# A graph layer with a sorted edge list: self adds by batches, one branch around the unused chunks, one reciprocal an edge, and a window of its own for each tile of edges

**Profile.** How to read it: one execution, slowest core, us unless ns; L and a number is a source line. 1 busy time by engine, 2 the same in 40 slices (tenths; PEclk the granted TensorE clock), 3 DMA queues, 4 the chain that set the end, 5 groups by cost and what they waited for, 6 DMA issues and landing times.

```text
span 729.4 us, 9057 instructions
## 1 busy us (share of the span) xinstructions
PE 445.9 (61%) x2256; PEld 355.3 (49%) x2256; DVE 523.0 (72%) x1351; ACT 203.5 (28%) x478; POOL 359.8 (49%) x341
## 2 busy tenths in 40 slices
PE   0733454554226931777876768687777767886485
PEld 0422343434113931655654556565455555665485
DVE  7968878796988114777777777777858777767435
ACT  4311122322061510233333332333332332222100
POOL 4007888888888720445455444445453544444000
PEclk9996567776555875989798998979986987679888
DMA  9950011111010120111111111111111111111024
GB/s 214 338 113 7 20 34 33 19 34 33 18 36 17 32 43 7 33 32 35 34 38 38 34 34 31 32 34 38 31 43 30 39 33 33 32 30 30 2 54 127
DMA packets 38948, 34.55 MB, mean 47 GB/s; under 512 B 15517, under 2 KB 34563, under 8 KB 38513
## 3 DMA queue, kind: packets, MB, share of 16 engines
q0 software_dynamic: 9472, 13.52, 7.9%
q1 hardware_dynamic: 22396, 13.96, 7.8%
q10 hardware_dynamic: 7020, 6.35, 2.7%
HBM read 23.32 MB, written 10.43 MB: 46 GB/s over the span
## 4 chain that ended last, share of the span: by engine, by line
PE 40%; DVE 30%; issue 17%; ACT 9%; DVEq 4%; POOL 0%; ACTq 0%; POOLq 0%
PE ps L1281 12%; PE ps L1270 6%; PE ps L1264 5%; DVE work L788 4%; ACT work L611 4%; PE ps L1261 4%; PE ps L1357 3%; PE ps L1185 3%; DVEq L1082 3%; ACT work L626 2%; DVE work L970 2%; PE ps L1224 2%; DVE big L784 2%; DVE big L984 2%; DVE big L789 2%
## 5 line engine op out<-in xcount | busy, mean ns | idle before, releaser
L448 POOL DMA_INDIRECT hT<-l_tab,src_g x200 | 201.0, 1005 | 234.3 <-DVE src_g L891 178.3
L1281 PE MATMUL ps<-work 128*128 128x144 f32 x800 | 151.7, 345 | 64.5 <-DVE cnt L975 41.9
L453 POOL DMA_INDIRECT rec_st<-rec_tab,ids x96 | 151.5, 1578 | 73.8 <-DVE ids L841 44.8
L1281 PEld LDWEIGHTS ps<-work 128*128 128x128 f32 x800 | 132.5, 235 | 71.8 <-issue 52.0
L984 DVE TENSOR_TENSOR big<-big,ps 128x432 f32 x100 | 60.3, 603 | 49.8 <-PE ps L1284 43.8
L1270 PE MATMUL ps<-w,work 128*128 128x256 f32 x200 | 70.4, 513 | 17.2 <-ACT work L628 17.2
L1270 PEld LDWEIGHTS ps<-w,work 128*128 128x128 f32 x200 | 48.5, 254 | 51.7 <-ACT work L628 43.3
L1224 PE MATMUL ps<-wl,hT 128*128 128x128 f32 x98 | 26.4, 363 | 68.8 <-DVE base L722 68.8
L611 ACT ACTIVATE work<-hT,recw 128x128 f32<-128x128 f32 x200 | 60.9, 389 | 24.7 <-DVEq L1070 15.0
L1224 PEld LDWEIGHTS ps<-wl,hT 128*128 128x128 f32 x98 | 20.6, 261 | 70.4 <-DVE base L722 70.4
L620 ACT ACTIVATE sinv<-frac 128x64 f32<-128x64 f32 x25 | 6.4, 256 | 170.4 <-DVE frac L903 170.4
(11 more groups left out here) (198 smaller groups left out, 803.7 us busy)
## 6 DMA issues: line engine op xcount, KB each, us to landing
hT<-l_tab,src_g POOLq DMA_INDIRECT x200, 2.5
base<-in_x SPq DMA_DIRECT2D x4, 768.0 KB, 13.2
l_tab<-lsb ACTq DMA_DIRECT2D x12, 256.0 KB, 2.3
rec_tab<-big ACTq DMA_DIRECT2D x1, 2716.0 KB
out_x<-base SPq DMA_DIRECT2D x6, 448.0 KB
rec_st<-rec_tab,ids POOLq DMA_INDIRECT x96, 2.4
work<-in_edge_attr SPq DMA_DIRECT2D x1, 1442.0 KB
big<-in_edge_attr SPq DMA_DIRECT2D x1, 1358.0 KB
```

Source lines behind the costliest of these rows:

```text
L448: po.indirect_dma_start(gath[:, s, t, :], None, l1_tab, bass.IndirectOffsetOnAxis(src_g[:, s, t:t + 1], 0)).then_inc(s_gat[s], 16)
L453: po.indirect_dma_start(rec_st[:, g, REC * t:REC * t + REC], None, rec_tab, bass.IndirectOffsetOnAxis(ids[:, G * g + t:G * g + t + 1], 0)) ...
L1281: mm(ps_s[q % 2][:, c, :], msg[:, 2 * q + t, P * c:P * (c + 1)], hot[:, s, 2 * q + t, :], start=(t == 0), stop=(t == 1))
```

**Old kernel.**

| What | Value |
|---|---|
| Median of three runs | 735.73 us |
| Profiled execution, its span | 731.35 us, 729.4 us |
| Granted TensorE clock, mean of the span | 0.786 |
| Busy: PE, DVE, POOL, ACT | 445.9, 523.0, 359.8, 203.5 us |
| Self adds (L722, 128x128, 49 of them), busy, idle before them | 16.4, 24.2 us |
| Indirect DMAs of records (L453), 96, mean of one | 1578 ns |
| Pair sums (L1281, 128x144 f32, 8 passes a pair) | 1.24 us a pair at 453.14 us |
| Adds to `agg` (L984, 128x432), 100, mean of one | 603 ns |
| First and last add to `agg` | 292.5 and 691.1 us |

**Reference program.**

```python
h = relu(layernorm(x))                                   # (6250, 128)
fd = d[:, None] * freqs                                  # freqs: (1..8) * pi / 6
rbf = where(abs(fd) < 1e-6, 1, sin(fd) / fd)
rbf = (d <= 6) * 0.5 * (cos(pi * d / 6) + 1) * rbf
w = silu(silu(rbf @ fc_w1 / sqrt(8)) @ fc_w2 / 8) @ fc_w3 / 8     # 128 weights an edge
sc = fctp(h, sc_w);  l1 = fctp(h, lin1_w)                # two linear maps of each node
msg = combine(l1[src], w, edge_attr)                     # (edges, 256)
agg = segment_sum(msg, dst) / max(segment_sum(1, dst), 1)
out = x + sc + tanh(agg_s @ alpha_w * a) * fctp(agg, lin2_w)
```

**Change tried.** Five parts. (1) The two linear maps of a block come from one matmul with 256 columns; ScalarE scales both, and VectorE adds the self term for four blocks at a time. (2) The `If`s of the chunks are nested, so that the first empty one skips the others, and the three largest lengths of the edge loop sit in one outer `If`. (3) The distance gets one reciprocal an edge; the frequencies go into the weights `w1`, and the selects for small values fall away. (4) A window begins at the destination of the tile's first slot, read by a matmul with a one-hot row, instead of at a minimum found by transposes and reductions. (5) Each tile has a window of 80 destinations of its own instead of one of 144 for a pair: 8 sums, 8 register loads and 8 adds a group instead of 4.

```diff
-WIN = 144
+WIN = 80
...
+            with engine.If(loops_n >= MANY):
+                for length in TURNS:
+                    if length >= MANY:
+                        some(length)
...
+        def each_chunk(engine, groups, first_of, chunks, work):
+            def chunk(c):
+                if c < chunks:
+                    with engine.If(groups > first_of(c)):
+                        work(c)
+                        chunk(c + 1)
+            chunk(1)
...
                 def add_self(batches=1):
-                    for b in range(lo, hi):
-                        dve.wait_ge(s_selfp, b + 1)
-                        v.scalar_tensor_tensor(out=base[:, b, :], in0=ps_self[b % 2], scalar=a_norm[:, b:b + 1], in1=base[:, b, :],
-                                               op0=ALU.mult, op1=ALU.add).then_inc(s_base, 1)
+                    for B in range(added[0], added[0] + batches):
+                        lo, hi = XB * B, min(XB * B + XB, NBLK)
+                        dve.wait_ge(s_lsb, hi)
+                        v.tensor_tensor(base[:, lo:hi, :], base[:, lo:hi, :], lss[:, B % 2, 0:hi - lo, C:2 * C], ALU.add).then_inc(s_base, 1)
...
-                a = own.did(v.reciprocal(rfd[:, :, :], fd[:, :, :]))
+                own.did(v.reciprocal(inv[:, :], dc[:, :]))
...
+            def windows(g, s):
+                dve.wait_ge(s_bc, g + 1)
+                v.tensor_copy(win0_i[:, s, :], ps_first).then_inc(s_win, 1)
+                v.tensor_tensor(dloc[:, s, :], recw[:, s, :, DST], ps_first, ALU.subtract).then_inc(s_win, 1)
+                dve.wait_ge(s_win, 3 * g + 2)
+                v.tensor_scalar(beyond[:, :], dloc[:, s, :], float(WIN - 1), 0.0, ALU.subtract, ALU.max).then_inc(s_bey, 1)
+                dve.wait_ge(s_bey, g + 1)
+                v.scalar_tensor_tensor(out=excess[:, :], in0=dloc[:, s, :], scalar=-1.0, in1=beyond[:, :], op0=ALU.mult, op1=ALU.max).then_inc(s_ex, 1)
...
             def half(i, s, own, ahead=True, following=True):            # VectorE
                 g = 2 * i + s
-                if following:
-                    extent(g + 1, own)
                 messages(g, s, i, own)
...
-                start = [dve.value_load(win0_i[0:1, s, q:q + 1], min_val=0, max_val=N - 1) for q in range(NPAIR)]
-                add_sum(g, s, 0, start[0])
-                if ahead:
-                    radial(g + 2, s, i + 1, own)
-                add_sum(g, s, 1, start[1])
-                if ahead:
-                    basis(g + 2, s, own)
-                add_sum(g, s, 2, start[2])
-                add_sum(g, s, 3, start[3])
+                start = [dve.value_load(win0_i[0:1, s, q:q + 1], min_val=0, max_val=N - 1) for q in range(G)]
+                for q in range(G):
+                    add_sum(g, s, q, start[q])
+                    if q == 1 and following:
+                        spans(g + 1, 1 - s)
+                    if q == 1 and ahead:
+                        radial(g + 2, s, i + 1, own)
+                    if q == 3 and ahead:
+                        basis(g + 2, s, own)
...
             def half(i, s, ahead=True, following=True):                 # TensorE
-                for q in range(NPAIR):
-                    pe.wait_ge(s_add, NPAIR * g + q + 1)
-                    pair_sum(q, s).then_inc(s_sum, 1)
+                for q in range(G):
+                    pe.wait_ge(s_add, G * g + q + 1)
+                    tile_sum(q, s).then_inc(s_sum, 1)
+                    if q == 0 and following:
+                        outside(g + 1)
...
                 if ahead:
                     radial_mlp(g + 2, s, False)
```

More of the change, by code:

```diff
@@ L206, in gnn_kernel @@
         ps_xT, ps_xc = ps[:, 0, :], ps[:, 1, :]
-        ps_l, ps_self = [ps[:, 2 + k, 0:C] for k in range(2)], [ps[:, 4 + k, 0:C] for k in range(2)]
+        ps_ls = [ps[:, 2 + k, 0:2 * C] for k in range(4)]
         ps_sq = ps[:, 6, 0:NBLK]
@@ L268, in gnn_kernel @@
         PLR = 9
-        NLATE = 2 + 2 * RBF
+        SETS = 6
+        NLATE = 5 + RBF
         NWL = len(weight_loads) - NLIN
@@ L276, in edge_loop, with some @@
             engine.reg_mov(done, 0)
-            for length in TURNS:
+            def some(length):
                 with engine.If(loops_n - engine.snap(done) >= length):
@@ L283, in edge_loop @@
                 engine.sem_inc(step, 1)
+            with engine.If(loops_n >= MANY):
+                for length in TURNS:
+                    if length >= MANY:
+                        some(length)
+            engine.sem_inc(step, 1)
+            for length in TURNS:
+                if length < MANY:
+                    some(length)
+        def each_chunk(engine, groups, first_of, chunks, work):
[5 more added lines that the diff above has]
+            chunk(1)
         block = ctx.enter_context(nc.Block())
@@ L377, in _ @@
             store_b(0)
-            for c in range(1, CHB):
-                with sp.If(groups_b > GB * c):
-                    store_b(c)
+            each_chunk(sp, groups_b, lambda c: GB * c, CHB, store_b)
             sp.sem_inc(s_sp, 1)
@@ L566, in lin1_out @@
                     act.wait_ge(s_ltab[B % 2], 16 * (B // 2))
-                for b in range(XB * B, min(XB * B + XB, NBLK)):
+                    act.wait_ge(s_base, B - 1)
+                first, last = XB * B, min(XB * B + XB, NBLK)
+                for b in range(first, last):
                     act.wait_ge(s_lp, b + 1)
-                    nc.scalar.activation(lsb[:, B % 2, b % XB, :], ps_l[b % 2], ACT.Copy, scale=a_norm[:, b:b + 1]).then_inc(s_lsb, 1)
-                first, last = XB * B, min(XB * B + XB, NBLK)
+                    nc.scalar.activation(lss[:, B % 2, b % XB, :], ps_ls[b % 4], ACT.Copy, scale=a_norm[:, b:b + 1]).then_inc(s_lsb, 1)
                 act.wait_ge(s_lsb, last)
-                act.dma_start(l1_v[:, first:last, :], lsb[:, B % 2, 0:last - first, :]).then_inc(s_ltab[B % 2], 16)
+                act.dma_start(l1_v[:, first:last, :], lss[:, B % 2, 0:last - first, 0:C]).then_inc(s_ltab[B % 2], 16)
             def lin_weights():
@@ L849, in _, with more_ids @@
             ids_out(0)
[L850 to L853, removed]
+            def more_ids(c):
+                hot_tiles(c)
+                ids_out(c)
+            each_chunk(dve, groups_a, lambda c: IDS[c][0] // G, len(IDS), more_ids)
             dve.sem_inc(s_ids, 1)
             sh = [recw[:, s, :, SH:SH + 4] for s in range(2)]
-            PER = 24
+            PER = 15
             class Steps:
@@ L900, in radial, with basis @@
-                own.need(b)
-                own.did(v.tensor_scalar(small[:, :, :], rfd[:, :, :], SMALL, None, ALU.is_lt))
-                own.need(own.n)
-                v.tensor_tensor(frac[:, :, :], turns[:, :, :], whole[:, :, :], ALU.subtract).then_inc(s_frac, 1)
-                own.did(v.copy_predicated(fd[:, :, :], small[:, :, :], one64))
+                own.need(a)
+                v.tensor_tensor(frac[:, :, :], turns[:, :, :], whole[:, :, :], ALU.subtract).then_inc(s_frac, 1)
+            def basis(g, s, own, first=False):
+                dve.wait_ge(s_sin, g + 1)
+                a = own.did(v.tensor_tensor(cut2[:, :], cosv[:, :], cosv[:, :], ALU.mult))
+                own.need(a)
+                a = own.did(v.scalar_tensor_tensor(out=cut[:, :], in0=recw[:, s, :, 0], scalar=CUTOFF, in1=cut2[:, :],
+                                                   op0=ALU.is_le, op1=ALU.mult))
+                own.need(a)
+                a = own.did(v.tensor_tensor(rcut[:, :], cut[:, :], inv[:, :], ALU.mult))
@@ L951, in messages, with spans @@
+            def spans(g, s):
+                dve.wait_ge(s_exp, g + 1)
+                v.tensor_reduce(span_i[:, s:s + 1], ps_out, AX_X, ALU.max).then_inc(s_win, 1)
             def messages(g, s, i, own):
@@ L987, in _, with far_windows @@
             dve.reg_mov(far_turns, 0)
-            def far_windows(g, s, span):
-                dve.wait_ge(s_add, NPAIR * g + NPAIR + 2)
+            far_sets = dve.alloc_register("far_sets_dve")
+            dve.reg_mov(far_sets, 0)
+            def far_windows(g, s):
+                dve.wait_ge(s_add, G * g + G + 2)
                 dve.sem_inc(s_far, 1)
-                with dve.Fori(1, FAR) as k:
-                    with dve.If(span >= WIN * k):
-                        turn = dve.snap(far_turns)
-                        dve.wait_ge(s_whot, turn + 1)
-                        v.tensor_scalar(dloc[:, s, :], dloc[:, s, :], float(WIN), None, ALU.subtract).then_inc(s_wdve, 1)
-                        v.tensor_scalar(win0_i[:, s, :], win0_i[:, s, :], WIN, NBLK * P, ALU.add, ALU.min).then_inc(s_wdve, 1)
-                        dve.wait_ge(s_wdve, 3 * turn + 2)
-                        one_hot(s).then_inc(s_wdve, 1)
-                        dve.wait_ge(s_wdve, 3 * turn + 3)
-                        v.tensor_copy(hot16[:, :, :], hot[:, s, :, :]).then_inc(s_whot, 1)
-                        for q in range(NPAIR):
```

(135 more changed lines are left out.)

128 lines of the change are left out of this document (45 added, 83 removed).

**Estimate beforehand.** The prediction took the edge loop's ring across engines, about 16 us a group, as the bound: 735.7 us, less 30 ahead of the loop, plus 92 in the loop, gives 798 us, range 764 to 826 us.

**Effect.** The edit cost 16.5% of the run time.

The changed kernel takes 858.0 us (857.55 to 858.49, four runs); the kernel before took 736.66 us beside it. The ratio is 1.1655, 95% interval 1.1579 to 1.1731. The span of the profiled execution is 856.3 us with a mean granted TensorE clock of 0.615; before it was 729.4 us with 0.786.

What follows compares the result with a forecast made beforehand.

Steps and rivals of the forecast that it cites:

- this round: Edge loop, one-hot and register loads through to the next one-hot: about 16 us a group, grows 3.9 us, about +92 us in all.
- register loads in VectorE's order: Ahead of add 0 in the edge loop: four more loads at about 0.62 us put add 0 some 2.4 us later.
- the sums behind add 0: Between basis and network: one add of about 0.4 us and two tile sums of about 0.65 us, 1.8 us with handoffs.
- shorter radial and basis: Edge loop, ahead of the network: their shortening gives back about 1.2 us a group.
- the clock was taken as it was: TensorE in the edge loop: the sum of terms has none for a changed clock; only the rival names a low clock.
- the front: Ahead of the loop: over 40 us removed, only some 30 count, as group 2's radial step waits for GpSimd's record DMAs.
- The strongest rival: Edge loop: loads and late sums overlap existing waits, a group costs 1 us more, about 728 us; faster by over 1%: 0.07.

**Why the direction was right and the size was wrong.**

The change makes the kernel slower by 121 us: 858.0 for 736.7 us, and the whole loss comes from one of its five parts, a window and a sum of its own for each tile of 128 edges. With that part alone undone the kernel took 684.6 us in its fastest run and 704.6 us in the median of four, so the part costs 173 us by the one and 153 us by the other, and the other four parts bring 51 or 31 us. The forecast was 798 us, slower by 62 us, with a range of 764 to 826 us.

In the edge loop the work goes round: one-hot and register loads, add 0, the sums and adds behind it, the network, the messages, the next one-hot. The forecast put 3.9 us a group on this round: 2.4 us for the loads, 1.5 us from add 0 to the network, and nothing for the network itself. The three grew by 2.35, 2.45 and 1.55 us on average. The step that failed most is the last: the clock was taken as it was.

**Where the loss lies.** Steps from the kernel with pairs (its fastest run), one condition at a time:

| Kernel (all with the other four parts) | Time | Step |
|---|---|---|
| Pairs in 144 columns, 4 loads, sums and adds a group | 684.6 us | |
| Tiles in 144 columns, 8 sums and adds, 4 loads, no stall | 761.3 us | +76.7 |
| The same with 8 loads | 817.6 us | +56.3 |
| The same with the long body of VectorE's loop | 837.0 us | +19.4 |
| The same with 80 columns: the changed kernel | 858.0 us | +21.0 |

The second kernel adds some tiles at a neighbour's start, and it and the third have no code for windows that these inputs never need. By the median of the kernel with pairs the first step is 56.7 us. It holds a change of the clock too: the granted clock from 320 to 620 us was 0.90 in the first kernel's trace and 0.79 in the second's. The steps depend on their order: taken alone at the low clock, four loads fewer gave 64 us and the short body 6.8 us.

**Right: register loads in VectorE's order are on the round.** The forecast put four more loads of window starts at 2.4 us a group, 60 us in all, because they run under the one-hot and add 0 waits for them. The time from the one-hot's start to add 0 grew from 2.93 to 5.28 us on average, and with four loads in place of eight the changed kernel took 794.2 us, 64 us less. The kernel before with its loads doubled, and nothing else, took 816.1 us for 735.3.

**Right in kind, too small in size: the sums behind add 0.** The forecast counted two tile sums of 0.65 us behind the basis. At the granted clock of the changed loop a sum takes 1.0 to 1.2 us, and not two but all six that the two banks leave over stand in a row behind add 0. From add 0 to the transposes that open the network it took 6.65 us on average, for 4.20 before, where the forecast had 1.5 us more with the shorter basis taken off.

**Wrong: shorter radial and basis give back 1.2 us a group.** They were not alone on their path. Before, basis and sum 3 ended at 459.82 and 459.85 us, the sum by this row:

```profile
459.56 0.29 PE L1284 MATMUL ps<-work,cnt 128*128 128x144 bf16 x2
```

A shorter basis leaves sum 3 as the end. In the kernel with pairs the way from add 0 to the transposes was 3.6 us in one half of the groups and 4.2 to 4.3 us in the other, for 4.1 to 4.2 before, and in the changed kernel the row of sums hides the basis altogether.

**Wrong: the clock was taken as it was.** The forecast's durations came from a loop at a granted clock of 0.85, and it put nothing on the network. The changed loop ran at 0.53, nearly all of it at the lower level (1.2 GHz), where the network's second matmul takes 1142 ns for 645. From the transposes to the next one-hot a group took 10.93 us for 9.38, which is some 37 us over the loop.

Windows of 80 columns are what costs the higher level: the changed kernel with 144 columns instead of 80 got 0.77 and was 21 us faster with more work. Idle time alone does not explain it. With four loads TensorE was busy 82% of the time with waits of at most 1.5 us and got 0.55, and the kernel before with eight loads had the idle times and got 0.83. What stands in the idle time counts, though: with five matmuls of 256 columns put there in each group the clock rose to 0.65 and the time fell by 21 us. The Trainium skill, TensorE: Matmul & The Clock Gate, section "What's actually happening", says that a gate passes half of the clock pulses unless the engine has been busy recently; the two levels agree with the rows, but here the share of time that the profile counts as busy did not tell which level was granted.

**Missed: code that never runs made VectorE's loop wait at its branch.** The forecast had no term for the way back to the loop's start. In the changed kernel VectorE idled 4.4 to 4.7 us behind the branch at seven turns, where the kernel before idled 0.9 us, and the instruction queue moved 66 packets for 32. With the never taken code for far windows left out, the idle time was 0.8 us and the queue moved 25 packets. The length of the body alone does not decide it, since the same body in the loop of two turns came round with 1.1 us. The Trainium skill, Runtime: NRT & Kernel Launch, section "Instruction fetch mechanics", says that a taken branch whose target is outside the two pages of code in hand forces a fetch by DMA; the packets agree. At the low clock the stall hides under the network (6.8 us), at the higher one it costs 19.4 us.

**Right: the front gains less than is removed.** Thirteen self adds of 662 ns replaced 49 with their waits, and TensorE's branching ahead of the loop fell from 26.9 to 8.2 us, over 40 us together. But GpSimd's chain of record DMAs ended as before (its last store at 265.69 us for 262.76), the radial step of group 2 waited 21.36 us for it, and the loop began 25.0 us earlier; the forecast had 30.

**The strongest rival did not come true.** It held that the change would end faster, at about 728 us, because loads and late sums would hide in waits that a low clock makes anyway. Neither hid: each grew in full, and at the low clock the late sums got longer.

What stays open: why the 80-column sums in float32 lose the higher level was not taken further, nor where in the code the stall at the branch begins, and how the price of the eight sums divides between handoffs and the clock under them was not tried. The runs with four loads at 80 columns and with doubled loads before are one execution each.

**What to carry to other kernels.**

On a round that goes through several engines, count what an engine's sequencer does in order (register loads, branches) like any instruction: four more loads of 0.62 us cost 56 to 64 us over 25 groups. Before halving the width of small matmuls, ask whether anything but the columns gets less: with the weights loaded as often as before, sums of 80 columns in a clock that fell to 0.53 took longer each than sums of 144 at 0.85 (423 for 345 ns). And when a path is made shorter, look for the one that ends beside it: basis and sum 3 had ended within 0.03 us of each other.

**What the runs showed of the hardware.**

- The granted clock did not follow the busy share: 0.55 at 82% busy with sums of 80 columns, 0.77 at 63% busy with the same sums in 144 columns, 0.85 at 74% before.
- In the changed kernel VectorE's loop of eight turns came round with 0.8 us of idle time when the code that a branch always skips was left out (192 instructions run in a turn). With that code in place it took 4.4 us or more, even with four register loads a group (164 run in a turn). Skipped code counts, though it never runs.
- A register load from a tile took 0.304 us and its arithmetic 0.187 us on VectorE's sequencer, 0.62 us from load to load, and loads did not overlap each other. The Trainium skill, DMA: Bandwidth & Descriptors, section "Latency and other measured facts", has a floor of about 600 ns for `tensor_load`; the spacing is near it, but the load's own record is half of it.
- The level changed inside a group: in one group of the kernel with tile sums of 144 columns, four loads and the short body, the clock was 0.50 under most of the sums and 1.00 under the network.
- The kernel with pairs varied more than the others, 684.61 to 710.78 us, with a mean granted clock of 0.844 in its fastest run and 0.779 in its slowest.
